# Graph attention with a residual norm on 8 cores: masks made in three parts, four node blocks loaded later, and the last tiles reordered

## What was changed

Three things. The mask of a chunk is made in three activations of 512, 512 and 1024 columns instead of two of 1024, and TensorE waits for each part. Node blocks 12, 13, 14 and 15 are loaded at chunks 21, 22, 26, 27 instead of 19, 20, 25, 26, and scored at 20, 21, 25, 26 instead of 19, 20, 24, 25; the broadcast of segment 6 moves from chunk 21 to 22, and uses bank 4 instead of 3; its side columns are zeroed by VectorE after segment 3 has used them, and the broadcast of segment 7 moves from the start of chunk 26 to its third column tile. The last tiles: in the last chunk the transposes and projections come one tile later, VectorE takes all sums of the second half ahead of the row ends, and row 5 is normalised on VectorE instead of ScalarE.

```diff
-PARTS = 2
+PART_AT = (0, 1, 2, JT)
+PARTS = len(PART_AT) - 1
-ADD_AT = (None,) + tuple(min(q + 8, 20) for q in range(1, 11)) + (20, 22, 23, 26, 26)
+ADD_AT = (None,) + tuple(min(q + 8, 20) for q in range(1, 11)) + (20, 22, 23, 25, 26)
-SCORE_AT = (None, 0, 2, 2, 4, 4, 5, 9, 10, 11, 16, 17, 19, 20, 24, 25)
-LOAD_AT = SCORE_AT[:NB - 2] + (25, 26)
-SPREAD_AT = (None, 1, 3, 6, 12, 18, 21, 26)
-SPREAD_BANK = (0, 0, 1, 4, 5, 6, 3, 7)
-SPREADS = {n: s for s, n in enumerate(SPREAD_AT) if s}
+SCORE_AT = (None, 0, 2, 2, 4, 4, 5, 9, 10, 11, 16, 17, 20, 21, 25, 26)
+LOAD_AT = SCORE_AT[:NB - 4] + (21, 22, 26, 27)
+SPREAD_AT = (None, (1, 0), (3, 0), (6, 0), (12, 0), (18, 0), (22, 0), (26, 2))
+SPREAD_BANK = (0, 0, 1, 4, 5, 6, 4, 7)
+ZEROED = 3
+SPREADS = {n: s for s, (n, t) in enumerate(SPREAD_AT[1:], 1)}
...
         def mask_part(part):
-            return slice(part * CW // PARTS, (part + 1) * CW // PARTS)
+            return slice(PART_AT[part] * HW, PART_AT[part + 1] * HW)
...
         def on_act(r):
-            return r < RT - 2
+            return r < RT - 3
...                                                     # ScalarE, the end
             normalise_act(act, fast, IT)
-            normalise_act(act, fast, IT + 1)
...                                                     # finish_top(s), VectorE
+                if s == ZEROED:
+                    nc.vector.memset(side(SPREAD_BANK[s]), 0.0).then_inc(side_zeroed, 1)
...                                                     # VectorE, the loop over chunks
-                if n in SPREADS:
+                at_start = n in SPREADS and SPREAD_AT[SPREADS[n]][1] == 0
+                if at_start:
                     finish_top(SPREADS[n])
...
                     if ADD_AT[q] == n:
                         add_block(q)
+                if n in SPREADS and not at_start:
+                    finish_top(SPREADS[n])
...                                                     # VectorE, the end
-            for r in range(IT, RT - 1):
+            for r in range(IT, RT):
                 sums(r)
                 reciprocal(dve, fast, r)
-            residual(dve, fast, IT)
-            sums(RT - 1)
-            reciprocal(dve, fast, RT - 1)
-            moments(dve, fast, IT)
-            deviation(dve, fast, IT)
-            end_of(dve, fast, IT + 1)
+            for r in range(IT, RT - 2):
+                end_of(dve, fast, r)
             end_of(dve, fast, RT - 2)
             end_of(dve, fast, RT - 1)
-            normalise_dve(dve, fast, RT - 2)
+            for r in range(RT - 3, RT):
+                normalise_dve(dve, fast, r)
             rows_held()
-            normalise_dve(dve, fast, RT - 1)
             raise_flag()
...                                                     # products(n), TensorE
                 for t, i in pairs:
+                    if t and i == 0 and n in SPREADS and SPREAD_AT[SPREADS[n]][1] == t:
+                        broadcast_top(SPREADS[n])
...
-                    if i == 0 and t % (JT // PARTS) == 0:
-                        pe.wait_ge(*mask_made(n, t * PARTS // JT))
+                    if i == 0 and t in PART_AT:
+                        pe.wait_ge(*mask_made(n, PART_AT.index(t)))
...
             def between_tiles(i):
-                if i >= 1:
-                    transpose_sums(pe, fast, IT + i - 1)
                 if i >= 2:
-                    project(pe, fast, IT + i - 2)
+                    transpose_sums(pe, fast, IT + i - 2)
+                if i >= 3:
+                    project(pe, fast, IT + i - 3)
...                                                     # TensorE, the end
-            transpose_sums(pe, fast, RT - 1)
             for r in range(RT - 2, RT):
-                project(pe, fast, r)
+                transpose_sums(pe, fast, r)
+                project(pe, fast, r - 1)
+            project(pe, fast, RT - 1)
```

More of the change, by code:

```diff
@@ L164, in build @@
         rescaled = [sem("rescaled0"), sem("rescaled1")]
+        side_zeroed = sem("side_zeroed")
         xsum_set, fold_set, prior_mm, prior_set = sem("xsum_set"), sem("fold_set"), sem("prior_mm"), sem("prior_set")
@@ L793, in products @@
                 opens, last_block = b == SEG_START[s], b == NB - 1
+                if n in SPREADS and SPREAD_AT[SPREADS[n]][1] == 0:
+                    broadcast_top(SPREADS[n])
+                if n == TOTAL_SLOT:
+                    total_nodes()
                 if n == 1:
@@ L797, in products @@
                     pe.wait_ge(top_set, SPREADS[n - 1] + 1)
+                    if SPREADS[n - 1] == ZEROED:
+                        pe.wait_ge(side_zeroed, 1)
                 if n == AT[(NB - LAST_BLOCKS, HALVES - 1)]:
```

## What the kernel has to compute

```python
H = X @ W_fc + b_fc                                   # 8192 x 256
scores = (H @ w_att[:d])[:, None] + (H @ w_att[d:])[None, :] + b_att
scores = where(A > 0, scores, -1e9)                   # A: 8192 x 8192 int32
alpha = softmax(scores, axis=1)
x = layernorm(X + alpha @ H)
```

## Where the time went without the edit

| | |
|---|---|
| Time, median of 3 | 158.6 us (158.58 to 159.07) |
| Profiled execution, its time | 159.0 us |
| Its span on the slowest core | 157.2 us (cores 155.7 to 157.2) |
| TensorE busy | 138.7 us (88%) |
| VectorE busy | 114.3 us (73%) |
| ScalarE busy | 112.7 us (72%), 67.4 us of it in 62 mask activations |
| GpSimd busy | 28.4 us (18%) |
| TensorE waiting for masks | 8.6 us, 8 times |
| ScalarE waiting for adjacency loads | 15.0 us, 13 times |
| Mean DMA rate from 100 to 120 us | 340 GB/s |

### Profiler output for the unedited kernel

One profiled execution on the slowest core, in us unless ns is written; L12 is line 12 of the kernel. 1 busy time (PEld: TensorE's weight loads), 2 busy tenths in 40 slices (PEclk: granted clock), 3 DMA queues, 4 the chain that ended last, 5 costly groups with the idle time before them and its releaser, 6 DMA issues.

```text
span 157.2 us, 3289 instructions; the slowest of 8 cores (155.7 to 157.2 us)
## 1 busy us (share of the span) xinstructions
PE 138.7 (88%) x1183; PEld 117.8 (75%) x1183; DVE 114.3 (73%) x401; ACT 112.7 (72%) x175; POOL 28.4 (18%) x58
## 2 busy tenths in 40 slices
PE   6988838969999987999999978999999999999930
PEld 6877626848888865888887856888888888887810
DVE  0289495199739497989899999374998994457780
ACT  3135659299998955998949488899888999633430
POOL 3400300310070000080000310130004300055270
PEclk9999995999999999999999999999999999999995
DMA  4999999999999999999999999999999991000325
GB/s 112 218 323 304 357 342 311 360 360 336 309 337 347 345 353 342 338 323 345 303 317 306 310 330 342 365 325 330 347 342 346 331 352 77 4 0 0 136 65 77
DMA packets 7650, 43.49 MB, mean 277 GB/s; under 512 B 848, under 2 KB 1104, under 8 KB 3536
## 3 DMA queue, kind: packets, MB, share of 16 engines
q1 hardware_dynamic: 7632, 43.26, 83.4%
HBM read 42.21 MB, written 1.05 MB: 275 GB/s over the span
## 4 chain that ended last, share of the span: by engine, by line
DMA 43%; PE 37%; ACT 9%; DVE 4%; POOL 2%; issue 2%; SPq 0%; ACTq 0%
DMA raw<-in_adjT 39%; PE banks L776 32%; ACT mask L439 6%; DMA x_all<-in_x_nodes 4%; PE banks L246 3%; ACT G L420 2%; POOL rstd L276 1%; PE banks L231 1%; DVE junk_dve L501 1%; DVE mask L632 1%; ACT banks L430 1%; PE banks L762 1%; POOL var L274 1%; DVE Zf L618 1%; PE banks L769 0%
## 5 line engine op out<-in xcount | busy, mean ns | idle before, releaser
L776 PE MATMUL banks<-G,mask 128*128 128x257 f16 x1024 | 119.3, 275 | 9.6 <-ACT mask L439 8.6
L776 PEld LDWEIGHTS banks<-G,mask 128*128 128x128 f16 x1024 | 99.0, 98 | 27.8 <-issue 10.0
L439 ACT ACTIVATE mask<-raw,step_bias 128x1024 f16<-128x1024 int32 x62 | 67.4, 1140 | 15.0 <-DMA raw<-in_adjT 15.0
L387 POOL TENSOR_TENSOR e<-euler,above 128x4 f32<-128x4 f32 (+1 forms) x15 | 17.5, 1179 | 99.8 <-DVE above L526 99.8
L420 ACT ACTIVATE G<-x_all,e 128x256 f16<-128x256 f32 x64 | 27.1, 496 | 4.1 <-POOL e L387 4.0
L541 DVE SCALAR_TENSOR_TENSOR G<-x_all,e,G 128x256 f16<-128x256 f32 x64 | 26.7, 481 | 4.5 <-ACT G L420 4.4
L501 DVE CUSTOM_DVE_ANT_0 junk_dve<-x_all,wd 128x256 bf16<-128x256 f32 x60 | 21.6, 421 | 0.3 <-DMA x_all<-in_x_nodes 0.3
L549 DVE TENSOR_SCALAR banks<-banks,e 128x257 f32<-128x257 f32 x28 | 11.7, 485 | 9.5 <-PE banks L776 6.7
L568 DVE TENSOR_TENSOR xsum<-xsum,x_all 128x1024 f32<-128x1024 f32 x14 | 17.1, 1220 | 0.0
L430 ACT ACTIVATE banks<-banks,e 128x257 f32<-128x257 f32 x28 | 10.7, 439 | 1.8 <-PE banks L776 1.8
L246 PE MATMUL banks<-consts,ZT 128*128 128x256 f32 x32 | 8.2, 382 | 0.0
(11 more groups left out here) (72 smaller groups left out, 66.3 us busy)
## 6 DMA issues: line engine op xcount, KB each, us to landing
raw<-in_adjT SPq DMA_DIRECT2D x32, 1024.0 KB, 16.3
x_all<-in_x_nodes SPq DMA_DIRECT2D x16, 512.0 KB, 17.2
out<-y SPq DMA_DIRECT2D x1, 512.0 KB, 3.0
consts<-in_W_att SPq DMA_DIRECT2D x1, 259.5 KB, 3.1
out<-y SPq DMA_DIRECT2D x1, 256.0 KB, 4.0
out<-y SPq DMA_DIRECT2D x2, 128.0 KB, 3.3
```

The source lines that it names most:

```text
L387: nc.gpsimd.tensor_tensor(e[:, cols], euler[:, 0:JT + with_factor], above[:, cols], ALU.pow).then_inc(e_set, 1)
L439: nc.scalar.activation(mask[:, n % MSK, at], raw[:, n % RAW, at], ACT.Sigmoid, bias=step_bias[:, 0:1], scale=200.0).then_inc(mask_set, 1)
L776: return nc.tensor.matmul(bank(h * IT + i)[:, 0:E1], mask[:, n % MSK, at:at + P], g_slot(b)[:, t, part, 0:E1], start=(b == 0 and t == 0 an ...
```

## A guess before measuring

From 20 to 100 us the loads were taken to bound the kernel, then TensorE almost to 147. Earlier chunk 22, ScalarE's cost and the tail summed as 158.6 - 1.2 + 0.3 - 0.7 = 157.0 us, range 155.6 to 158.9.

## Timing with the edit

The edit cost 0.93% of the run time.

| | before | after |
|---|---|---|
| Time, median of 6 | 158.95 us (158.58 to 159.21) | 160.61 us (159.79 to 160.79) |
| Ratio to before, 95% interval | | 1.0093 (1.0061 to 1.0126) |
| Span of the slowest core, profiled execution | 157.2 us | 159.0 us |
| ScalarE busy; its mask activations | 112.7; 67.4 us in 62 | 117.4; 73.3 us in 93 |
| TensorE waiting for masks | 8.6 us | 6.3 us |

What follows compares the result with a forecast made beforehand.

Steps and rivals of the forecast that it cites:

- Chunk 22 becomes the next wait and starts 1.2 us earlier: Loads: chunk 22 lands near 102.6 us; its products start near 103.3 instead of 104.5, about 1.2 us gained.
- That lead reaches the end: From chunk 22 to the kernel's end: the sum takes the whole 1.2 us off 158.6 us.
- ScalarE takes back 0.3 us: Masks of the last eleven chunks: ScalarE has little room for 2 us more work, expected to cost 0.3 us.
- The price of one chunk: Masks on ScalarE: three activations instead of two cost about 0.18 us more per chunk.
- Block 15 comes late but just in time: Block 15 lands 3 us later; its diagonal moves from 116.5 to about 119.7 us, just before TensorE wants it in chunk 26.
- The strongest way to slower: Chunks 26 to 30: ScalarE sets the pace, block 15 is late, TensorE waits some 2.5 us; 159.5 us; slower 0.17.
- The tail brings 0.7 us: Last tiles: products end about 1.5 us earlier, VectorE's row ends then bind; about 0.7 us reaches the end.

## Afterwards

### Why the prediction was wrong

The prediction said 157.0 us (155.6 to 158.9) and faster; measured were 160.61 us against 158.95, ratio 1.0093.

The main cause is a wait that the prediction never looked at. ScalarE makes the masks of the last chunks and only behind them copies the first transposed sums, which TensorE needs in the middle of its work on chunk 30. Before, that copy was done 0.35 us ahead of its use. The change made it 2.08 us later on the slowest core, and TensorE stands still for 1.7 us on every core. With nothing altered but two of these copies moved between the parts of the last mask, the kernel took 158.42 us where the changed kernel took 160.51 on the same chip and the kernel before 159.21. The loss is this order of work on ScalarE, and without it the change is worth 0.3% (ratio 0.9966, 0.9937 to 0.9995). That is still less than the 1.0% that was forecast: in the changed kernel's trace the gain from the earlier loads is gone by chunk 28.

Step by step:

- **Chunk 22 becomes the next wait and starts 1.2 us earlier.** Right, and a little more: 103.05 against 104.57 us in the trace, 1.5 us.
- **That lead reaches the end.** This step failed. At the start of chunk 28 the lead was 0.05 us. TensorE waits 0.97 us in the middle of chunk 26 for the diagonal of the last segment, the broadcast itself takes 0.27 us longer behind the wait, and the rest went in the products before. The prediction let block 15's diagonal start at 119.7 us and called that just before TensorE wants it. But the diagonal takes 0.3 us, and the products from chunk 22 to there take 16.4 us, so that from the forecast start of 103.3 TensorE wants it ready at 119.7. It started at 120.08 and was ready at 120.37, with TensorE there at 119.45. VectorE had waited 1.82 us for block 14 and 0.45 us for G, and had an addition of 1.22 us in front of the scores of block 15. The profile's chain leads from the diagonal through that addition and the low part of G to ScalarE's masks, not to block 15's load. With masks in two parts and all else kept, the wait was 0.8 us or less on every core, so the masks' added time is part of it; how the rest divides was not tried.
- **ScalarE takes back 0.3 us.** This is the term that was most wrong: the stall behind ScalarE's queue is 1.7 us. The price of one chunk was right, 0.19 us more (forecast 0.18). The traces have 713 ns for an activation of 512 columns and 1137 ns for one of 1024. The Trainium skill, page "ScalarE: Activation LUTs", section "What ACT_TABLE_LOAD costs", gives an activation whose bias is a pointer operand of one value per partition as about 280 ns + 0.833 ns per element, and an overlap of 93 ns back to back. By that page one more activation costs an estimated 280 - 93 = 187 ns, and the traces agree. What was wrong is the place. The prediction asked whether a mask is in time for its product, and they nearly all were: behind the start of chunk 22 TensorE waits for no mask on the slowest core and at most 0.22 us at a time on the others. It did not ask what stands behind the masks in ScalarE's order. With the masks in two parts again and the rest of the change kept, the stall was 0.8 to 0.9 us; with three parts alone in the kernel before, it was 1.2 to 1.8 us on seven of eight cores, at a ratio of 1.0076 (1.0043 to 1.0110).
- **Block 15 comes late but just in time.** It also delays the weights of the last segment. In the profiled execution ScalarE idles where they are due on all eight cores (0.15 to 1.03 us), ahead of the G blocks, the masks and the copies. On the slowest core the run of work begins 1.34 us later: 0.49 us of it is this idle time, and most of the rest is the mask before it, which waited for its load and took three parts.
- **The strongest way to slower: 2.5 us of waits in chunks 26 to 30, at 159.5 us.** The waits came there and add up to 2.65 us, 0.97 for the diagonal in chunk 26 and 1.68 for the copy in chunk 30. But neither is a wait for a mask, as ScalarE at the pace of the products would give, and slower had a chance of only 0.17.
- **The tail brings 0.7 us.** Partly. The last products end 1.47 us earlier, counted from the same point (forecast 1.5), the last normalisation 0.5 us, the span only 0.1. The span ends 4.3 us after the last normalisation instead of 3.9. The last three stores are issued within 1.5 us instead of 2.0, and the check of the rows now stands behind the last normalisation; which of these costs the time was not tried. Putting the loads and broadcasts back, with and without the reordered tiles, gave 1.0058 and 1.0076 with overlapping intervals, so the worth of the tiles is not settled.

On the slowest core it adds up so: 0.05 us are gained up to chunk 28, 1.9 us lost by the end of the first projection, 0.1 us gained behind it, and the span is 159.0 us instead of 157.2.

Neither of the two, the third mask part and the late weights of the last segment, is needed for a stall: each time one of them was undone, one remained. Undoing the masks' third part left a ratio of 1.0050 (1.0015 to 1.0085), putting the loads back left 1.0058 (1.0029 to 1.0088), and the changed kernel was at 1.0076 to 1.0093. These intervals overlap, so how the loss divides between the two is not shown.

### What to carry to other kernels

When an engine off the critical path gets more work, follow its queue to the end and ask what else stands in it: the products' masks were in time, but a small copy behind them was not, and its slack was only 0.35 us. Read the slack of every hand-over between engines in the stretch, above all where a loop ends and another kind of work begins. A wait that has the same length on all cores while the loads differ, as here, suggests that both of its ends hang on one event, and the place to look is the order of work between that event and the wait.

### What the runs showed that was not expected

- The stall of 1.7 us was the same on all eight cores, in both profiled executions of the changed kernel. From the last broadcast to ScalarE's start on the G blocks it was 3.31 or 3.32 us on all eight cores of the first of them. With the loads put back the stall was 0.8 to 1.8 us; on its slowest core a load released ScalarE.
- One chip ran the unaltered kernel before in 161.63 us and another in 159.21 (158.95 in the runs beside the first measurement of the change): at least 1.5% between chips, nearly twice the effect under study. Only ratios to a kernel run beside it could be compared.
